# A decoder layer's tail: the combine and last LayerNorm of each token group are shared out over VectorE, ScalarE and GpSimd

## The chip, the core and the metric

The kernel runs on one core of a Trainium2 chip. The metric is the device time of one execution in microseconds (us). The time before is the median of three timed executions, 1153.72 us (1152.28 to 1155.21). The profile is of another single execution, which took 1151.77 us.

## The reference, cut to what matters

The layer works on 64 batches of 64 tokens of 128 features, 4096 token rows. Three stages stand one after another, and the last is a block with attention and a mixture of experts. The part in question is the end of it:

```python
# moe_ff: eight experts, two are kept for each token
probs = jax.nn.softmax(t @ w_gate, axis=-1)
tw, ti = lax.top_k(probs, TOP_K)
tw = tw / jnp.sum(tw, axis=-1, keepdims=True)
for e in range(N_EXPERTS):
    we = jnp.sum(jnp.where(ti == e, tw, 0.0), axis=-1)
    h = jax.nn.gelu(t @ w1[e] + b1[e]) @ w2[e] + b2[e]
    out = out + we[:, None] * h
# ...
x = _layernorm(x + _L0_ffn_ref(x, ...), axis=-1)      # (x - mean) / sqrt(var + eps)
```

So each token's output is (s - mean) / sqrt(var + eps) with s = x1 + share0 * first + share1 * second. Here first and second are the results of its two experts, and x1 already holds what must be added to them.

## The kernel before, in words

`moe_stage` is the last stage of the program. Its main part runs 39 blocks of 256 rows through the experts. GpSimd scatters the rows of results by indirect DMA into `mixed_scr` in device memory (L2014 and L2017), so that the two results of a token lie side by side. When all scatters have landed, the tail begins. It works on 8 groups (g = 0 to 7) of 512 tokens, that is 4 tiles (n = 0 to 3) of 128 tokens on 128 partitions, each 128 features wide.

In the tail each engine runs its own program in the written order, and semaphores tie them together:

- SyncE (its DMA queue is SP) loads group g into `mixed`, 512 KB, at L1991. There are four buffers, so the load of group g waits from g = 4 on for `combined` of group g - 4. Only after all eight loads does the same queue come to the eight stores of `fin` (L1994), each behind `o_ready` of its group. The store of group 0 therefore cannot be issued before `combined` of group 3.
- VectorE does, per group, four operations for share0 * first + x1, four for share1 * second + that (all L2192, into `acc`), the statistics (`moments`: L815, L820 and L823 write `stats`, `mean` and `var`), and then the normalisation of the group before (`finish(g - 1)`, which calls `normalise`, L836, into `fin`).
- GpSimd does one small power per group, var to the -0.5 (`root`, L829, into `rstd`).
- ScalarE and TensorE have nothing in the tail.

`acc`, `fin` and the statistics have two buffers each. From g = 2 on, `finish(g)` waits for the store of group g - 2 to have landed (`stored`), and the first add of group g waits for `o_ready` of group g - 2.

Of the kernel before, what the change touches and what calls it, by code (L numbers as in the profile page):

```python
# [31 lines left out]
ALU = mybir.AluOpType  # L32
ACT = mybir.ActivationFunctionType
AX = mybir.AxisListType

P = 128
B, S, D = 64, 64, 128
# [4 lines left out]
G = NTOK // GT  # L42
GB = GT // S
TILES = GT // P
# [51 lines left out]
def decoder_layer(nc, a, out):  # L96
    with ExitStack() as whole:
# [62 lines left out]
        w["dealt"] = [sem("dealt0"), sem("dealt1")]  # L160
        attend_stage(nc, a, w, scr, sem)
        moe_stage(nc, a, w, scr, out, sem)


# [676 lines left out]
def group_tiles(t, g):  # L841

    return t[:, bass.ds(g * TILES, TILES), :]
# [1064 lines left out]
def moe_stage(nc, a, w, scr, out, sem):  # L1908
# [3 lines left out]
    TL = 4  # L1912
# [3 lines left out]
    SPENT = G  # L1916
    y_out = [sem(f"mo_y_out{i}") for i in range(YR)]
    x_in, mixed_in, stored = w["stored"], w["stored"], w["kq_in"]
    rows_from, stored_from = 32, 16 * 2 * HD * NCH // 2
# [4 lines left out]
    def mixed_landed(g):  # L1924
        loads = (NB - 1 - g % TL) // XR + 1
        return rows_from + 16 * loads + 16 * (g // TL + 1)

    cols = w["cols"]
    with ExitStack() as ctx:
        def mem(name, shape, n=2, dt=F32):  # L1930
            return [ctx.enter_context(nc.sbuf_tensor(f"mo_{name}{i}", shape, dt)) for i in range(n)]

        def bank(name, shape, n):
            return [ctx.enter_context(nc.psum_tensor(f"mo_{name}{i}", shape, F32)) for i in range(n)]
# [17 lines left out]
        share, = mem("share", [P, 2, G * TILES], 1)  # L1952
# [5 lines left out]
        gel = mem("gel", [P, FC, BS])  # L1958
        y = mem("y", [P, WT, D], YR)
        mixed = mem("mixed", [P, TILES, 2, D], TL)  # L1960
        acc = mem("acc", [P, TILES, D])
        fin = mem("fin", [P, TILES, D])
        ps_x = bank("ps_x", [P, 512], 2)
        ps_h = bank("ps_h", [P, 512], FC)
        ps_y = bank("ps_y", [P, 512], 2)
        ln = LayerNorm(nc, ctx, sem, w, "mo_ln")
# [3 lines left out]
        def used(slot, j):  # L1970

            return 32 * (j // slot + 1)
# [26 lines left out]
        @block.gpsimd  # L1999
        def _(pool):  # L2000
            nc.gpsimd.iota(marks[:], pattern=[[BS, MOST]], base=0, channel_multiplier=0,
                           allow_small_or_imprecise_dtypes=True).then_inc(ruled, 1)
            nc.gpsimd.iota(block_no[:], pattern=[[1, NB]], base=0, channel_multiplier=0,
                           allow_small_or_imprecise_dtypes=True).then_inc(ruled, 1)
            nc.gpsimd.memset(below[:], 0.0).then_inc(ruled, 1)
            pool.wait_ge(ruled, SPENT + 3)
            for e in range(1, NE):
                nc.gpsimd.memset(below[:, e, 0:e], 1.0).then_inc(ruled, 1)
            for j in range(NB):
                pool.wait_ge(based, SPENT + j + 1)  # L2010
                if j >= YR:
                    pool.wait_ge(y_out[j % YR], used(YR, j - YR))
                ids = rows[j % XR][:, :, D:D + 1].rearrange("p n o -> p (n o)")
                nc.gpsimd.tensor_copy(where[j % YR][:], ids).then_inc(indexed, 1)  # L2014
                pool.wait_ge(indexed, SPENT + j + 1)
                for n in range(WT):
                    nc.gpsimd.indirect_dma_start(  # L2017
                        out=scr["mixed_scr"][:, :],
                        out_offset=bass.IndirectOffsetOnAxis(ap=where[j % YR][:, n:n + 1], axis=0),
                        in_=y[j % YR][:, n, :], in_offset=None,  # L2020
                        bounds_check=2 * NTOK - 1, oob_is_err=False).then_inc(y_out[j % YR], 16)
            for g in range(G):
                ln.root(pool, w["halfpow"], g % 2, g)

        @block.tensor
        def _(pe):
# [44 lines left out]
        @block.scalar  # L2071
        def _(act):
            nc.scalar.activation(ratio[:], w["margin"][:], ACT.Exp).then_inc(exped, 1)
            act.wait_ge(b1_turned, SPENT + 1)
            nc.scalar.copy(b1[:], ps_h[0][:, 0:NJ]).then_inc(b1_ready, 1)
            act.wait_ge(b1_ready, SPENT + 1)
            act.wait_ge(planned, SPENT + 1)

            def stage(j, e):
                if j >= 2:  # L2080
                    act.wait_ge(lifted, SPENT + (j - 1) * FC)
                nc.scalar.activation(wt_lo[j % 2][:], w["w1_lo"][:, bass.ds(e * FC, FC), :], ACT.Identity
                                     ).then_inc(w_low_in, 1)

            expert = act.value_load(plan[0:1, 0, 0:1], min_val=0, max_val=NE - 1)
            stage(0, expert)
            for j in range(NB):
                if j + 1 < NB:
                    following = act.value_load(plan[0:1, 0, j + 1:j + 2], min_val=0, max_val=NE - 1)
                    stage(j + 1, following)  # L2090
                for c in range(FC):
                    act.wait_ge(lifted, SPENT + j * FC + c + 1)
                    if j >= 2:
                        act.wait_ge(lowered, SPENT + j - 1)
                    nc.scalar.activation(gel[j % 2][:, c, :], ps_h[c][:, 0:BS], ACT.Gelu_apprx_tanh,  # L2095
                                         bias=b1[:, bass.ds(expert * FC + c, 1)]).then_inc(gelued, 1)
                expert = following

        @block.vector
        def _(dve):  # L2100
            def after(k):
# [30 lines left out]
                                           op0=ALU.mult, op1=ALU.add).then_inc(stepped, 1)  # L2132
# [42 lines left out]
                    add_base(j - 2, experts[j - 2])  # L2175
            add_base(NB - 1, experts[NB - 1])

            def finish(g):
                if g >= 2:
                    dve.wait_ge(stored[g % 2], stored_from + 16 * (g // 2))  # L2180
                ln.normalise(dve, acc[g % 2], fin[g % 2], g % 2, g).then_inc(o_ready, 1)

            for g in range(G):
                j = g % 2
                dve.wait_ge(mixed_in[g % TL], mixed_landed(g))
                if g >= 2:
                    dve.wait_ge(o_ready, SPENT + g - 1)
                for c in range(2):
                    for n in range(TILES):
                        t = g * TILES + n  # L2190
                        inp = w["x1"][:, t, :] if c == 0 else acc[j][:, n, :]
                        last = nc.vector.scalar_tensor_tensor(out=acc[j][:, n, :], in0=mixed[g % TL][:, n, c, :],  # L2192
                                                              scalar=share[:, c, t:t + 1], in1=inp, op0=ALU.mult, op1=ALU.add)
                    last.then_inc(begun if c == 0 else combined, 1)
                    dve.wait_ge(begun if c == 0 else combined, SPENT + g + 1)
                ln.moments(dve, acc[j], j, g)
                if g:
                    finish(g - 1)
            finish(G - 1)


# [21 lines left out]
```

## Time and profile before

| | us |
|---|---|
| median of three timed executions | 1153.72 |
| the profiled execution | 1151.77 |
| its span in the trace | 1150.0 |
| tail, from the first operation on loaded rows to the last normalisation's end | 1101.52 to 1144.56 |
| from there to the end of the span | 5.4 |
| busy in the whole span: VectorE | 823.0 (72%) |
| TensorE matmul | 793.5 (69%) |
| GpSimd | 574.2 (50%) |
| ScalarE | 486.6 (42%) |

The shares of busy time are means over stages with different limits. They say little about the tail, which is about 4% of the span; the rows further down are from the tail and, for operations that the tail does not have, from earlier stages. In all rows times are in us from the start of the span, except mean and minimum, median and maximum durations of one instruction, which are in ns.

### The profile page before, as it was taken

To read this page: it belongs to the slowest core of one execution; us is meant where nothing else is said; L and a number is where in the kernel's file an instruction comes from. 1 tells how busy PE (TensorE), PEld (TensorE's weight loads), DVE (VectorE), ACT (ScalarE), POOL (GpSimd) and SP (SyncE) were. 2 spreads that over 40 slices of the span, in tenths; PEclk is the share of its full clock that TensorE was granted. 3 is DMA by queue.
4 is the path that set the end of the run, shared out by engine and by line. 5 is a ranking of instruction groups with operands and counts; after the bars stand their busy time and mean duration, and the time that the engine had idled before them with its cause. 6 is when DMAs were issued, how large, how long until landed. Compare 5 with 4: busy or idle time off the path is not lost. (4 is left out here: it accounts for less than half of the span.)

```text
span 1150.0 us, 19184 instructions
## 1 busy us (share of the span) xinstructions
PE 793.5 (69%) x5756; PEld 617.5 (54%) x5756; DVE 823.0 (72%) x2119; ACT 486.6 (42%) x936; POOL 574.2 (50%) x680
## 2 busy tenths in 40 slices
PE   2766746667667669899993687878876308999900
PEld 1326713333346548677771466666665308999900
DVE  0995699999946657888885377888888415566457
ACT  1774345555533244444441254544443005666500
POOL 1301456666634368787775133244445733666621
PEclk9985558887885579999997698999999558999955
DMA  9961957866401063344500400000000112232152
GB/s 158 376 264 49 310 174 195 205 168 157 137 20 37 19 146 74 74 94 96 98 4 22 137 2 2 4 18 21 21 21 21 38 38 67 68 83 75 46 150 69
DMA packets 80886, 108.01 MB, mean 94 GB/s; under 512 B 18401, under 2 KB 47380, under 8 KB 78625
## 3 DMA queue, kind: packets, MB, share of 16 engines
q1 hardware_dynamic: 70496, 79.83, 27.5%
q0 software_dynamic: 6992, 26.92, 6.2%
q8 instruction: 43, 0.70, 0.3%
q10 hardware_dynamic: 3312, 0.21, 0.2%
q14 instruction: 43, 0.34, 0.1%
HBM read 73.60 MB, written 34.24 MB: 94 GB/s over the span
## 5 line engine op out<-in xcount | busy, mean ns | idle before, releaser
L1241 POOL TENSOR_TENSOR xa_hid_lo<-xa_hid,xa_hid_hi 128x512 fp32r<-128x512 f32 x96 | 134.5, 1418 | 50.9 <-ACT xa_hid_hi L1171 50.7
L1171 ACT ACTIVATE xa_hid_hi<-xa_hid 128x512 fp32r<-128x512 f32 x128 | 79.9, 632 | 116.2 <-DVE xa_hid L1208 115.8
L695 POOL TENSOR_TENSOR qs<-state,qrep 128x512 f32<-128x512 f32 x64 | 80.6, 1270 | 67.3 <-PE ps_o L749 41.7
L1208 DVE SCALAR_TENSOR_TENSOR xa_hid<-xa_ps_h,xa_gates 128x512 f32<-128x512 f32 x128 | 85.3, 685 | 35.8 <-PE xa_ps_h L1116 28.6
L2017 POOL DMA_INDIRECT mixed_scr<-mo_y,mo_where x78 | 76.7, 983 | 42.5 <-POOL mo_where L2014 29.5
L760 PE MATMUL ps_g<-wsel,esel 128*16 128x512 f32 x64 | 43.7, 772 | 77.4 <-POOL wsel L703 77.3
L749 PE MATMUL ps_o<-qs,ident 128*128 128x256 f32 x256 | 80.3, 462 | 0.0
L645 ACT ACTIVATE state<-ps_state 128x256 f32<-128x256 f32 x128 | 42.2, 381 | 89.3 <-DVE ps_work L719 86.0
L749 PEld LDWEIGHTS ps_o<-qs,ident 128*128 128x128 f32 x256 | 55.3, 230 | 43.8 <-issue 34.3
L2095 ACT ACTIVATE mo_gel<-mo_ps_h,mo_b 128x256 f32<-128x256 f32 x156 | 61.5, 474 | 39.2 <-PE mo_ps_h L2049 39.2
L2058 PE MATMUL mo_ps_y<-bT,mo_gel 128*128 x624 | 75.9, 275 | 0.0
L1529 PE MATMUL at_ps_s<-at_kx,at_qx 128*128 128x256 f32 x256 | 73.9, 440 | 0.8 <-DVE at_prob L1781 0.8
L2058 PEld LDWEIGHTS mo_ps_y<-bT,mo_gel 128*128 128x128 f32 x624 | 73.0, 192 | 0.0
L1681 ACT ACTIVATE at_pT<-at_ps_p 128x512 f32<-128x512 f32 x64 | 34.8, 594 | 74.1 <-PE at_ps_p L1539 74.1
L1114 PE MATMUL xa_ps_o<-xa_hid_hi,xa_pout 128*128 128x512 f32 x128 | 52.2, 407 | 14.3 <-DVE xa_hid_lo L1213 12.5
L1529 PEld LDWEIGHTS at_ps_s<-at_kx,at_qx 128*128 128x128 f32 x256 | 54.9, 225 | 10.8 <-DVE at_prob L1781 1.2
L1114 PE MATMUL xa_ps_h<-xa_x_hi,xa_pin 128*128 128x512 f32 x128 | 52.2, 408 | 10.2 <-DVE xa_hid L1208 6.6
L1779 DVE TENSOR_REDUCE at_top<-at_ps_s 128x16 f32<-128x1024 f32 x32 | 38.9, 1217 | 24.6 <-PE at_ps_s L1529 24.6
L829 POOL TENSOR_TENSOR at_ln_rstd<-at_ln_var,halfpow 128x4 f32<-128x4 f32 x8 | 8.4, 1044 | 92.4 <-DVE at_ln_var L823 92.4
L760 PEld LDWEIGHTS ps_g<-wsel,esel 128*16 128x16 f32 x64 | 3.8, 99 | 93.2 <-POOL wsel L703 76.7
L1115 PE MATMUL xa_ps_h<-xa_x_lo,xa_pin 128*128 128x512 f32 x128 | 51.3, 401 | 0.0
L1116 PE MATMUL xa_ps_h<-xa_x_hi,xa_pin 128*128 128x512 f32 x128 | 51.1, 399 | 0.0
(278 smaller groups left out, 2385.3 us busy)
## 6 DMA issues: line engine op xcount, KB each, us to landing
slots_scr<-empty_rows POOLq DMA_DIRECT2D x17, 1056.0 KB, 22.9
krep<-k_scr SPq DMA_DIRECT2D x64, 256.0 KB, 4.7
qrep<-q_scr SPq DMA_DIRECT2D x64, 256.0 KB, 7.2
xa_gates<-gate_scr SPq DMA_DIRECT2D x8, 2048.0 KB, 14.2
mo_rows<-slots_scr SPq DMA_DIRECT2D x39, 132.0 KB, 2.3
mo_mixed<-mixed_scr SPq DMA_DIRECT2D x8, 512.0 KB, 4.0
k_scr<-kT SPq DMA_DIRECT2D x8, 256.0 KB, 9.2
q_scr<-qT SPq DMA_DIRECT2D x8, 256.0 KB, 9.6
```

What stands on the lines that cost most here:

```text
L695: nc.gpsimd.tensor_tensor(qs[hc % 2][:, :, t % HC, :], kept[t % 2][:], qrep[c % 2][:, :, t % CH, :], ALU.mult).then_inc(qs_made, 1)
L749: last = nc.tensor.matmul(ps_o[hc % 2][:, 0:HC * B], w["ident"][:], qs[hc % 2][:, i, :, :].rearrange("p t b -> p (t b)"), start=(i == 0), ...
L1114: nc.tensor.matmul(out, w_hi[:, m, :], o_hi, start=start, stop=False)
L1115: nc.tensor.matmul(out, w_hi[:, m, :], o_lo, start=False, stop=False)
L1116: return nc.tensor.matmul(out, w_lo[:, m, :], o_hi, start=False, stop=stop)
L1171: nc.scalar.activation(hid_hi[m % NS][:], hid[m % NB][:], ACT.Identity).then_inc(high, 1)
L1208: nc.vector.scalar_tensor_tensor(out=hid[m % NB][:], in0=ps_h[m % NB][:], scalar=0.0, in1=gates[j][:, m // XC, :], op0=ALU.max, op1=ALU.mu ...
L1241: nc.gpsimd.tensor_tensor(hid_lo[m % NS][:], hid[m % NB][:], hid_hi[m % NS][:].bitcast(F32), ALU.subtract).then_inc(low_pool, 1)
L1529: last = nc.tensor.matmul(ps_s[u % 2][:, b * 2 + hp, :, :].rearrange("p r s -> p (r s)"), qx[j][:, u * UB + b, 2 * hp:2 * hp + 2, :].rearr ...
L2017: nc.gpsimd.indirect_dma_start(out=scr["mixed_scr"][:, :], out_offset=bass.IndirectOffsetOnAxis(ap=where[j % YR][:, n:n + 1], axis=0), in_ ...
L2058: last = nc.tensor.matmul(ps_y[j % 2][:, n * P:(n + 1) * P], gel[j % 2][:, c, n * P:(n + 1) * P], w["w2"][:, bass.ds((e * FC + c) * D, D)] ...
L2095: nc.scalar.activation(gel[j % 2][:, c, :], ps_h[c][:, 0:BS], ACT.Gelu_apprx_tanh, bias=b1[:, bass.ds(expert * FC + c, 1)]).then_inc(gelue ...
```

## The change

The work of a group is shared out over three engines. The arithmetic is the same up to rounding and the form of the last step: instead of (acc - mean) * rstd it is acc * rstd + centre, with centre = -mean * rstd.

- ScalarE: `part` = share0 * first, four activations with a scale column per partition; and `fin` = acc * rstd + centre, four activations with a scale column and a bias column. In program order it does the scaling of g, then `finish(g - 1)`.
- GpSimd: `begin_sum(g)`, one add of 128x512, part = part + x1; then the power as before; then `centre` = minus_mean * rstd, 128x4. In program order `begin_sum(g + 1)` stands ahead of the power and the `centre` of g.
- VectorE: four operations for acc = share1 * second + part, the statistics as before, and one small -mean.
- SyncE: nothing changes.

```diff
@@ gpsimd @@
+            def begin_sum(g):
+                pool.wait_ge(scaled, g + 1)
+                nc.gpsimd.tensor_tensor(part[g % 2][:], part[g % 2][:], group_tiles(w["x1"], g), ALU.add).then_inc(begun, 1)
+
+            begin_sum(0)
             for g in range(G):
+                if g + 1 < G:
+                    begin_sum(g + 1)
                 ln.root(pool, w["halfpow"], g % 2, g)
+                pool.wait_ge(negated, g + 1)
+                pool.wait_ge(ln.rstd_done, g + (1 + ln.before))
+                if g >= 2:
+                    pool.wait_ge(o_ready, SPENT + g - 1)
+                nc.gpsimd.tensor_tensor(centre[g % 2][:], minus_mean[g % 2][:], ln.rstd[g % 2][:], ALU.mult).then_inc(centred, 1)
@@ scalar @@
+            def finish(g):
+                act.wait_ge(centred, g + 1)
+                if g >= 2:
+                    act.wait_ge(stored[g % 2], stored_from + 16 * (g // 2))
+                for n in range(TILES):
+                    last = nc.scalar.activation(fin[g % 2][:, n, :], acc[g % 2][:, n, :], ACT.Identity,
+                                                bias=centre[g % 2][:, n, :], scale=ln.rstd[g % 2][:, n, :])
+                last.then_inc(o_ready, 1)
+
+            act.wait_ge(weighed, SPENT + 3)
+            for g in range(G):
+                act.wait_ge(mixed_in[g % TL], mixed_landed(g))
+                if g >= 2:
+                    act.wait_ge(combined, SPENT + g - 1)
+                for n in range(TILES):
+                    t = g * TILES + n
+                    last = nc.scalar.activation(part[g % 2][:, n, :], mixed[g % TL][:, n, 0, :], ACT.Identity,
+                                                scale=share[:, 0, t:t + 1])
+                last.then_inc(scaled, 1)
+                if g:
+                    finish(g - 1)
+            finish(G - 1)
@@ vector @@
-            def finish(g):
-                if g >= 2:
-                    dve.wait_ge(stored[g % 2], stored_from + 16 * (g // 2))
-                ln.normalise(dve, acc[g % 2], fin[g % 2], g % 2, g).then_inc(o_ready, 1)
-
             for g in range(G):
                 j = g % 2
                 dve.wait_ge(mixed_in[g % TL], mixed_landed(g))
+                dve.wait_ge(begun, SPENT + g + 1)
                 if g >= 2:
                     dve.wait_ge(o_ready, SPENT + g - 1)
-                for c in range(2):
...
+                for n in range(TILES):
+                    t = g * TILES + n
+                    last = nc.vector.scalar_tensor_tensor(out=acc[j][:, n, :], in0=mixed[g % TL][:, n, 1, :],
+                                                          scalar=share[:, 1, t:t + 1], in1=part[j][:, n, :],
+                                                          op0=ALU.mult, op1=ALU.add)
+                last.then_inc(combined, 1)
+                dve.wait_ge(combined, SPENT + g + 1)
                 ln.moments(dve, acc[j], j, g)
-                if g:
-                    finish(g - 1)
-            finish(G - 1)
+                nc.vector.tensor_scalar(minus_mean[j][:], ln.mean[j][:, :, 0:1], -1.0, None, ALU.mult).then_inc(negated, 1)
```

ScalarE's order in the tail now, from the scaling of group 3 to the normalisation of group 4 (ScalarE had no row there). In the names of waits, `mo_centred` is `centred`, `mi_biased` is `combined`, `kq_stored` stands for the load of a group and `kq_in` for its store, `mi_x1_ready` is `o_ready`:

```order
L2131 ACTIVATE mo_part<-mo_mixed,mo_share 128x128 [waits mi_biased,kq_stored3]
L2131 ACTIVATE mo_part<-mo_mixed,mo_share 128x128 x3
L2120 ACTIVATE mo_fin<-mo_acc,mo_centre,mo_ln_rstd 128x128 [waits kq_in0,mo_centred]
L2120 ACTIVATE mo_fin<-mo_acc,mo_centre,mo_ln_rstd 128x128 x3
L2131 ACTIVATE mo_part<-mo_mixed,mo_share 128x128 [waits mi_biased,kq_stored0]
L2131 ACTIVATE mo_part<-mo_mixed,mo_share 128x128 x3
L2120 ACTIVATE mo_fin<-mo_acc,mo_centre,mo_ln_rstd 128x128 [waits kq_in1,mo_centred]
L2120 ACTIVATE mo_fin<-mo_acc,mo_centre,mo_ln_rstd 128x128 x3
```

The scaling of group 4 stands behind the normalisation of group 2, and the normalisation of group 3 behind both.

GpSimd's order at the end of the tail, before (one row for the eight powers):

```order
L829 TENSOR_TENSOR mo_ln_rstd<-mo_ln_var,halfpow 128x4 [waits ln_var_done] x8
```

and now, the first two groups:

```order
L2028 TENSOR_TENSOR mo_part<-mo_part,x 128x512 [waits mo_scaled] x2
L829 TENSOR_TENSOR mo_ln_rstd<-mo_ln_var,halfpow 128x4 [waits ln_var_done]
L2039 TENSOR_TENSOR mo_centre<-mo_minus_mean,mo_ln_rstd 128x4 [waits ln_rstd_done,mo_negated]
L2028 TENSOR_TENSOR mo_part<-mo_part,x 128x512 [waits mo_scaled]
L829 TENSOR_TENSOR mo_ln_rstd<-mo_ln_var,halfpow 128x4 [waits ln_var_done]
L2039 TENSOR_TENSOR mo_centre<-mo_minus_mean,mo_ln_rstd 128x4 [waits ln_rstd_done,mo_negated]
```

A power that stood alone now has the add of the next group ahead of it and a multiply behind it.

## Rows read from the trace of the kernel before

**Rows 1.** Busy time of each engine in the last five periods (windows view).
```profile
1122.30:1144.60 22.30, 0.00 (x0) 0.00 (x0) 21.06 (x96) 0.00 (x0) 4.18 (x4) 0.50 0.19 55
```
**Rows 2.** VectorE, one period (timeline): start, duration, engine, line, operation, output<-inputs, count.
```profile
1132.19 1.12 DVE L836 TENSOR_SCALAR mo_fin<-mo_acc,mo_ln_mean,mo_ln_rstd 128x128 f32<-128x128 f32 x4
1133.41 1.14 DVE L2192 SCALAR_TENSOR_TENSOR mo_acc<-mo_mixed,mo_share,x 128x128 f32<-128x128 f32 x4
1134.58 1.14 DVE L2192 SCALAR_TENSOR_TENSOR mo_acc<-mo_mixed,mo_share,mo_acc 128x128 f32<-128x128 f32 x4
1135.76 0.87 DVE L815 BATCH_NORM_STATS2 mo_ln_stats<-mo_acc 128x6 f32<-128x128 f32 x4
...
1137.08 0.17 DVE L823 TENSOR_SCALAR mo_ln_var<-mo_ln_mean 128x4 f32<-128x4 f32 x1
1137.16 1.11 DVE L836 TENSOR_SCALAR mo_fin<-mo_acc,mo_ln_mean,mo_ln_rstd 128x128 f32<-128x128 f32 x4
```
**Rows 3.** The first store, in the chain that ended last: start, duration, what.
```profile
1117.53 0.36 SPq L1991
1117.89 0.04 issue
1117.94 4.28 DMA out_dram<-mo_fin
```
**Rows 4.** Beginning and end of the tail (timeline).
```profile
1101.52 1.14 DVE L2192 SCALAR_TENSOR_TENSOR mo_acc<-mo_mixed,mo_share,x 128x128 f32<-128x128 f32 x4 [10.83 <-DMA mo_mixed<-mixed_scr]
...
1105.27 1.13 DVE L2192 SCALAR_TENSOR_TENSOR mo_acc<-mo_mixed,mo_share,x 128x128 f32<-128x128 f32 x4
1105.45 1.07 POOL L829 TENSOR_TENSOR mo_ln_rstd<-mo_ln_var,halfpow 128x4 f32<-128x4 f32 x1 [9.50 <-DVE mo_ln_var L823]
...
1122.24 1.11 DVE L836 TENSOR_SCALAR mo_fin<-mo_acc,mo_ln_mean,mo_ln_rstd 128x128 f32<-128x128 f32 x4 [3.21 <-DMA out_dram<-mo_fin]
...
1142.30 1.05 POOL L829 TENSOR_TENSOR mo_ln_rstd<-mo_ln_var,halfpow 128x4 f32<-128x4 f32 x1 [3.92 <-DVE mo_ln_var L823]
1143.45 1.11 DVE L836 TENSOR_SCALAR mo_fin<-mo_acc,mo_ln_mean,mo_ln_rstd 128x128 f32<-128x128 f32 x4 [0.20 <-POOL mo_ln_rstd L829]
```
**Rows 5.** ScalarE, other stages (groups by shape): count | busy us, mean ns.
```profile
L373 ACT ACTIVATE conv<-ps_p,cols,taps 128x512 f32<-128x512 f32 x24 | 18.8, 783 | 0.0
L371 ACT ACTIVATE pad<-ps_p,cols 128x512 f32<-128x512 f32 x24 | 16.7, 694 | 14.0 <-DVE vT L393 11.1 <-PE ps_p L347 2.9
L1675 ACT ACTIVATE at_vx<-at_ps_m 64x128 f32<-64x128 f32 x64 | 13.9, 265 | 7.9 <-PE at_ps_m L1520 7.5
L364 ACT ACTIVATE xT<-ps_t 128x512 f32<-128x512 f32 x8 | 4.9, 616 | 11.1 <-PE ps_t L336 11.1
```
**Rows 6.** ScalarE, four activations in a row (timeline).
```profile
649.77 0.88 ACT L1675 ACTIVATE at_vx<-at_ps_m 64x128 f32<-64x128 f32 x4 [2.17 <-PE at_ps_m L1520]
...
1041.18 1.57 ACT L2095 ACTIVATE mo_gel<-mo_ps_h,mo_b 128x256 f32<-128x256 f32 x4 [1.06 <-PE mo_ps_h L2049]
```
**Rows 7.** GpSimd, other stages (groups by shape).
```profile
L695 POOL TENSOR_TENSOR qs<-state,qrep 128x512 f32<-128x512 f32 x64 | 80.6, 1270 | 67.3 <-PE ps_o L749 41.7 <-ACT state L645 25.5
L1414 POOL TENSOR_SCALAR at_hh<-at_hh 128x4 f32<-128x4 f32 x8 | 2.1, 266 | 0.7
L1414 POOL TENSOR_SCALAR at_hx<-at_hx 128x4 f32<-128x4 f32 x8 | 1.8, 230 | 0.6
```
**Rows 8.** Hand-overs in the attention stage: ScalarE to GpSimd, and GpSimd to itself (timeline).
```profile
662.75 0.78 ACT L1656 ACTIVATE at_h1T<-at_ps_m,cols 128x512 f32<-128x512 f32 x1
663.59 0.61 POOL L1451 COPY at_h1T<-at_h1T 128x512 f32<-128x512 f32 x1 [23.37 <-ACT at_h1T L1656]
...
741.76 1.27 POOL L1391 TENSOR_TENSOR x<-at_h,x 128x512 f32<-128x512 f32 x1
742.99 0.25 POOL L1420 TENSOR_TENSOR at_rank_in<-at_rank_in,region 128x32 f32<-128x32 f32 x1
743.32 0.32 POOL L1422 TENSOR_TENSOR at_slot<-at_pick,at_rank_in 128x64 f32<-128x64 f32 x1
```
**Rows 9.** VectorE and GpSimd side by side (lines by themselves): duration ns minimum/median/maximum.
```profile
L534 DVE TENSOR_TENSOR kT<-kT,sc_rb x8: 691/692/1773, 105.4 to 138.4; 128x512 f32 x6, 128x512 f32<-128x512 f32 x2
L516 POOL TENSOR_TENSOR vT<-vT,sc_rb x8: 1262/1717/1767, 105.4 to 138.4; 128x512 f32 x6, 128x512 f32<-128x512 f32 x2
L2192 DVE SCALAR_TENSOR_TENSOR mo_acc<-mo_mixed,mo_share,x x32: 340/346/352, 1101.5 to 1139.2; 128x128 f32<-128x128 f32 x32
```

More of the change, by code:

```diff
@@ L1960, in moe_stage @@
         mixed = mem("mixed", [P, TILES, 2, D], TL)
+        part = mem("part", [P, TILES, D])
         acc = mem("acc", [P, TILES, D])
+        minus_mean = mem("minus_mean", [P, TILES, 1])
+        centre = mem("centre", [P, TILES, 1])
         fin = mem("fin", [P, TILES, D])
+        scaled, negated, centred = (sem("mo_" + n) for n in ("scaled", "negated", "centred"))
         ps_x = bank("ps_x", [P, 512], 2)
@@ L2185, in _ @@
                 dve.wait_ge(mixed_in[g % TL], mixed_landed(g))
+                dve.wait_ge(begun, SPENT + g + 1)
                 if g >= 2:
                     dve.wait_ge(o_ready, SPENT + g - 1)
-                for c in range(2):
[L2189 to L2195, printed above, removed]
+                for n in range(TILES):
[5 more added lines that the diff above has]
+                dve.wait_ge(combined, SPENT + g + 1)
                 ln.moments(dve, acc[j], j, g)
-                if g:
-                    finish(g - 1)
-            finish(G - 1)
+                nc.vector.tensor_scalar(minus_mean[j][:], ln.mean[j][:, :, 0:1], -1.0, None, ALU.mult).then_inc(negated, 1)
 _OUT_SHAPE = (64, 64, 128)
```

## The prediction, made before the changed kernel had run

> **What bounds the kernel now.** The change touches only the tail, so I read the tail alone. First the busy time of the engines in its second part: VectorE is busy for 21.06 of 22.30 us, GpSimd for 4.18 us, ScalarE for nothing [rows 1]. VectorE is the bound there. Then the timeline gives the period: one normalisation starts at 1132.19 and the next at 1137.16, 4.97 us, filled by 1.1 us of normalising, two times 1.14 us of combining, and the statistics [rows 2]. Third, the chain of waits shows the one interruption. The last load goes out at 1117.53, when the combine of group 3 is done, and only behind it the first store, issued at 1117.94 and landed 4.28 us later, at 1122.22 [rows 3]. The normalisation of group 2 starts at 1122.24 [rows 4]; from it on the tail is four periods of 4.97 and a close, in which power and normalisation of group 7 stand alone and end at 1143.45 + 1.11 = 1144.56 [rows 4]. Behind that, 5.4 us of store and program end don't change.
>
> **What VectorE gives away.** Four combines and four normalisations, 1.14 and 1.11 us, leave its period. From the start of the second combine to the end of the variance it takes 2.67 us (1134.58 to 1137.25) [rows 2]. The new -mean is one more operation like the 0.17 us of the variance row. So VectorE needs some 2.9 us per group, and if it were still the bound the tail would shrink. I look at what else must happen between one group and the next.
>
> **The ring that the new order makes.** ScalarE does the scaling of g + 1 only after the normalisation of g - 1. GpSimd does the add of g + 1 before the power and centre of g. And the normalisation of g needs centre of g. So, group after group: normalise g - 1 (ScalarE), scale g + 1 (ScalarE), add g + 1, power g, centre g (GpSimd), normalise g (ScalarE). Nothing in it can overlap, although each engine is idle half the time. Its terms:
>
> - Scaling, four activations of 128x128 with a scale column. Four without any column take 0.88 us [rows 6]. A column costs about 0.09 us each: 616 ns without, 694 with one, 783 with two [rows 5]. 0.88 + 4 x 0.093 = 1.25 us. Bounds: 0.88 (the column is free in a row of four) and 1.57, four of twice the width with one column [rows 6].
> - Normalising, with two columns: 0.88 + 8 x 0.093 = 1.62 us; bounds 0.88 and 1.57 + 0.37 = 1.94. The next activation follows with an overlap of about 0.06 us, since four of 265 ns make 0.88 [rows 5, 6].
> - The add of 128x512 on GpSimd: 1.27 us, with 1.23 from its start to the next instruction's [rows 7, 8]. Bounds 1.26 and 1.77 [rows 9].
> - The power: 1.05, as now [rows 4]. Centre is 128x4; the like took 0.23 to 0.27 for one input [rows 7]; I take 0.20 to 0.30 and in the sum 0.22.
> - Hand-overs: ScalarE to GpSimd 0.06; GpSimd to itself behind a semaphore 0.08 (742.99 + 0.25 to 743.32) [rows 8]; GpSimd out 0.10 (1143.35 to 1143.45) [rows 4].
>
> Ring: 1.62 - 0.06 + 1.25 + 0.06 + 1.23 + 1.05 + 0.08 + 0.22 + 0.10 = 5.55 us, against 4.97. VectorE's 2.9 us for g lie inside it: they begin at the end of the add of g, and the power of g is asked for only a whole ring later. Between the bounds the ring is 4.4 to 6.8 us.
>
> **The two engines at one port.** In an earlier stage VectorE's operation with two inputs in SBUF took 692 ns by the median and 1773 once, and GpSimd's add, alone 1262, took 1717 by the median beside it [rows 9]: whichever starts second waits for the other. In the ring the large add meets an idle VectorE, but not at the start: the add of group 1 and VectorE's first combine both want to begin at about 1104.1. By that row the combine comes 1.08 us late (1773 - 692). I put 1.08 in the sum; the other end is 0.
>
> **The tail, step by step.** The first rows have landed at 1101.5 [rows 4]. Scaling 0 ends 1102.77, add 0 at 1104.10, combine and variance of group 0 (0.1 hand-over, 1.08 port, 2.67) at 1107.95; power, centre and hand-overs (0.09 + 1.05 + 0.08 + 0.22 + 0.10) 1109.49; normalisation 0 ends 1111.11, normalisation 1 a ring later, 1116.66. Scaling 3 ends 1117.85, add 3 at 1119.18, combine 3 (1.14) at 1120.42, against 1117.53 before. So the first store lands at 1122.22 + 2.89 = 1125.11. Normalisation 2 could begin at 1116.66 + 5.55 - 1.62 = 1120.59 and must wait for that; it ends 1126.75. Four rings: 1148.95 for normalisation 6. The last group closes with no add behind it: from the end of add 7 it is 0.1 + 2.67 + 0.09 + 1.05 + 0.08 + 0.22 + 0.10 + 1.62 = 5.93, where normalisation 6 takes 1.05 + 0.08 + 0.22 + 0.10 + 1.62 - 0.04 = 3.03 from the same point; 2.90 more, 1151.85. Before it was 1144.56, so the tail is 7.3 us longer: 2.9 by the late first store and 0.5 by a longer normalisation in it, 4 x 0.58 = 2.3 by the rings, 1.6 by the close (2.90 against 1.33, from 1122.24 + 1.11 + 4 x 4.97 = 1143.23 to 1144.56).
>
> Against the profiled execution this is 1151.77 + 7.3 = 1159.1 us. The median of the timed runs stands 1.95 us above it, so what a median will show is **1161.0 us**, 0.6% slower.
>
> **A rule that speaks for more.** Beside the power of group 0, which began at 1105.45 in the midst of combines, no combine took over 352 ns [rows 4, 9]; a small GpSimd operation did not hold VectorE up. The Trainium skill (SBUF — State Buffer, section SBUF: two separate sides) says that a VectorE operation with two SBUF inputs and a GpSimd operation that reads SBUF share an exclusive lock on a port, so that whichever starts first blocks the other for its whole instruction, small or large. With that rule the trace agrees for the large add (1717 ns and 1773 ns) and not for the power (352 ns at most); taken at its word it would give the first rival below.
>
> **Rivals.**
>
> - The power holds the port. After each add GpSimd starts the power of g - 1 about 0.14 us before VectorE starts the combine of g. If the combine then waits until the power ends, 1.05 - 0.14 = 0.9 us, it counts twice, at combine 3 (the first store) and at group 7: 1161.0 + 1.8 = 1162.8. Against it is the row above. The Trainium skill's rule of the shared port (SBUF — State Buffer) would make this so. Chance 0.06.
> - The ring is heavier, 6.0 to 6.8 us: columns cost more in sequence, or centre with its three waits takes longer. Five rings enter the end (one before combine 3, four after), so +0.45 to +1.25 each gives 1163.3 to 1167.3. Chance 0.12.
> - Not slower: the columns are free in a row of four. Both ScalarE terms become 0.88 and the ring 5.55 - 0.74 - 0.37 = 4.44, under the 4.97 of before. Then scaling 0 ends 1102.40, normalisation 0 at 1110.00, normalisation 1 at 1114.44, combine 3 at 1117.83; the first store lands 1122.52, normalisation 2 ends 1123.42, normalisation 6 at 1141.18 and the last at 1144.08, 0.5 us before the 1144.56 of now: 1153.2, and 1152.1 without the port's 1.08, no change. The place is the same ring, and the point from which it decides is a ring of 5.55 - 3.8 / 5 = 4.8 us, below which the result is within 0.3%. For it: four in a row overlap somewhat. Against it: four with one column and 256 wide make 1.57 [rows 6], and half the width takes some 0.1 off each, not the 0.17 that this needs. Chance 0.08.
> - The ring does not close: ScalarE and GpSimd run ahead and VectorE, at 2.9 us, is the bound. Combine 0 starts at 1105.28, combine 3 ends at 1115.1, the first store lands at 1119.8, normalisation 2 ends 1121.4, and five periods of 2.9 end at 1135.9, 8.7 us early: 1145.0. This would need the order of instructions to be other than I read it. Chance 0.04.
>
> **How the numbers follow.** My forecast, ring 5.1 to 6.0 with or without the port's 1.08 us, has 0.70; its own range is 1157.7 to 1163.3 (five rings of -0.45 to +0.45, and -1.08). The range of 8 in 10 takes in part of the heavy and of the light case: 1155.5 to 1164.5. About 0.3%, 3.5 us, is what a measurement of this kernel tells from no change. Slower by more: 0.69 + 0.06 + 0.12 and nothing of the light ring, 0.87; within: the light case and a rest, 0.09; faster: 0.04.
>
> **What would show it.** In the profile after, normalisations on ScalarE should follow each other at 5.5 us, the add of g + 1 starting right behind the scaling, GpSimd's wait for ScalarE and ScalarE's for GpSimd being the large ones, and VectorE idle for some 2.6 us per group behind an add on GpSimd. The first store should be issued near 1121, and normalisation 2 wait for it some 4.5 us. The first combines should be long, or the add of group 1 be. Wrong would be: a ring under 5.1 (then four activations of 1.25 and 1.62 are the term at fault), VectorE without idle time, or a loss that lies outside 1101 to 1150.

## The result, and the profile after

| | kernel before | changed kernel |
|---|---|---|
| median of 18 timed executions, us | 1152.03 (1148.54 to 1155.35) | 1157.64 (1153.70 to 1161.71) |
| ratio to before | | 1.0047 (95%: 1.0032 to 1.0061) |
| span of the profiled execution | 1150.0 | 1153.2 |
| first operation on loaded rows, in the trace | 1101.52 | 1097.94 |
| end of the last normalisation | 1144.56 | 1148.20 |
| tail, the difference of the two | 43.04 | 50.26 |

The changed kernel is slower by 5.6 us in the medians; the ratio times 1152 gives 5.4, with an interval of 3.7 to 7.0 us. The tail is 7.22 us longer. In this one profile it also began 3.6 us earlier, though no instruction ahead of the tail was changed; that is taken up at the end of the experiments.

The timeline of the changed kernel, from the normalisation of group 3 to that of group 4 (columns as in rows 2; the numbers of the lines have shifted with the edit), stands here with the rows of the ring alone:

```profile
1127.21 1.65 ACT L2120 ACTIVATE mo_fin<-mo_acc,mo_centre,mo_ln_rstd 128x128 f32<-128x128 f32 x4 [2.68 <-POOL mo_centre L2039]
...
1128.77 1.26 ACT L2131 ACTIVATE mo_part<-mo_mixed,mo_share 128x128 f32<-128x128 f32 x4
1130.11 1.26 POOL L2028 TENSOR_TENSOR mo_part<-mo_part,x 128x512 f32<-128x512 f32 x1 [2.93 <-ACT mo_part L2131]
1131.32 1.02 POOL L829 TENSOR_TENSOR mo_ln_rstd<-mo_ln_var,halfpow 128x4 f32<-128x4 f32 x1
1131.45 1.14 DVE L2225 SCALAR_TENSOR_TENSOR mo_acc<-mo_mixed,mo_share,mo_part 128x128 f32<-128x128 f32 x4 [2.76 <-POOL mo_part L2028]
1132.47 0.20 POOL L2039 TENSOR_TENSOR mo_centre<-mo_minus_mean,mo_ln_rstd 128x4 f32<-128x4 f32 x1
...
1132.71 1.65 ACT L2120 ACTIVATE mo_fin<-mo_acc,mo_centre,mo_ln_rstd 128x128 f32<-128x128 f32 x4 [2.68 <-POOL mo_centre L2039]
```

Read it as a relay. Normalise, scale, add, power, centre, normalise: each starts within 0.13 us of the end of the one before, on whichever engine it is, and from one normalisation to the next it is 5.50 us here and 5.49 in the mean of four. The combine on VectorE is the one row that stands beside the ring and not in it. VectorE had been idle for 2.76 us when it began. In [rows 2] the same stretch was filled by VectorE's own rows, with gaps of 0.10 us at most, 4.97 us.

The waits of the changed kernel in the tail say the same in sums (who waited, for whom: us in total, times, longest):

```profile
DVE mo_acc L2225 <- POOL mo_part L2028: 35.3, 7, 13.6
POOL mo_part L2028 <- ACT mo_part L2131: 29.5, 8, 7.7
ACT mo_fin L2120 <- POOL mo_centre L2039: 19.9, 7, 5.3
...
ACT mo_fin L2120 <- DMA out_dram<-mo_fin: 7.4, 1, 7.4
```

Three engines wait for each other in turn. None of them comes near to being full, as the busy times from the first store's landing to the end show (columns: window, length, busy time of PE, PEld, VectorE, ScalarE and GpSimd, clock, DMA share, GB/s; it answers to [rows 1], where VectorE was busy for 94%):

```profile
1121.70:1148.20 26.50, 0.00 (x0) 0.00 (x0) 10.50 (x60) 14.54 (x40) 10.94 (x14) 0.50 0.16 52
```

ScalarE is busy for 55% of it, VectorE for 40%, GpSimd for 41%. Start and end of the tail in the timeline of the changed kernel, which answer to [rows 3, 4]:

```profile
1097.94 1.28 ACT L2131 ACTIVATE mo_part<-mo_mixed,mo_share 128x128 f32<-128x128 f32 x4 [14.38 <-DMA mo_mixed<-mixed_scr]
...
1100.68 2.15 DVE L2225 SCALAR_TENSOR_TENSOR mo_acc<-mo_mixed,mo_share,mo_part 128x128 f32<-128x128 f32 x4 [13.61 <-POOL mo_part L2028]
1100.74 1.42 POOL L2028 TENSOR_TENSOR mo_part<-mo_part,x 128x512 f32<-128x512 f32 x1 [0.17 <-ACT mo_part L2131]
...
1117.29 31.31 SPq L1998 DMA_DIRECT2D out_dram<-mo_fin  x8
...
1121.72 1.65 ACT L2120 ACTIVATE mo_fin<-mo_acc,mo_centre,mo_ln_rstd 128x128 f32<-128x128 f32 x4 [7.44 <-DMA out_dram<-mo_fin]
...
1146.55 1.65 ACT L2120 ACTIVATE mo_fin<-mo_acc,mo_centre,mo_ln_rstd 128x128 f32<-128x128 f32 x4 [1.22 <-POOL mo_centre L2039]
```

VectorE's first combine, beside GpSimd's second add, takes 2.15 us in place of 1.14. It began 0.06 us ahead of that add; its second instruction is the long one, 1351 ns. The first store is issued 19.35 us after the first operation (16.42 before), and the normalisation of group 2 waits for it: its centre was ready at 1116.97 (1116.73 + 0.20 + 0.04), so by 4.75 us.

What follows the tail is not quite the same either. From the end of the last normalisation to the end of the span it is 5.4 us before and 5.0 us in the changed kernel. SyncE's wait for TensorE at the end of the program has the difference, in the kernel before and then in the changed one:

```profile
SPq L1929 <- PEq L1929: 2.8, 1, 2.8
```

```profile
SPq L1929 <- PEq L1929: 2.4, 1, 2.4
```

So from the first operation on loaded rows to the end of the span the changed kernel takes 6.8 us more (55.26 against 48.48).

### The profile page after: what moved, and what is told of

Read it like the earlier page. It is cut to its first block and busy times, and to the rows that moved or that the text cites. A ratio compares the mean times of both kernels' runs of the same rounds, so it can differ in the third digit from the quotient of the medians.

```text
span 1153.2 us, 19225 instructions
## 1 busy us (share of the span) xinstructions
PE 797.9 (69%) x5756; PEld 623.1 (54%) x5756; DVE 802.7 (70%) x2063; ACT 509.1 (44%) x1000; POOL 585.9 (51%) x696
## 5 line engine op out<-in xcount | busy, mean ns | idle before, releaser
L1114 PE MATMUL xa_ps_o<-xa_hid_hi,xa_pout 128*128 128x512 f32 x128 | 52.7, 412 | 14.0 <-DVE xa_hid_lo L1213 12.6
L1116 PE MATMUL xa_ps_o<-xa_hid_hi,xa_pout 128*128 128x512 f32 x128 | 50.9, 398 | 0.0
```

The costliest lines, as they stand in the source:

```text
L1114: nc.tensor.matmul(out, w_hi[:, m, :], o_hi, start=start, stop=False)
L1116: return nc.tensor.matmul(out, w_lo[:, m, :], o_hi, start=False, stop=stop)
```

## The experiments

Theory: a ring through ScalarE and GpSimd, made by the order in which ScalarE does its two jobs, sets the pace at 5.5 us per group. To it come a port at the start, where GpSimd's add and VectorE's combine hold each other up, and a first store that both kernels wait for. Main rivals: GpSimd and ScalarE are simply too slow for this work; handing over between engines eats the gain; VectorE still sets the pace.

"Tail" below is always from the first operation on loaded rows to the end of the last normalisation, in the trace of that kernel. Time is the ratio to the kernel before with its 95% interval.

| kernel | tail, us | against 43.04 | ratio of times (95%) | times 1152, us |
|---|---|---|---|---|
| changed | 50.26 | +7.2 | 1.0047 (1.0032 to 1.0061) | +5.4 |
| changed, once more | 50.38 | +7.3 | 1.0081 (1.0055 to 1.0107) | +9.3 |
| changed, ScalarE two groups ahead | 34.71 | -8.3 | 0.9929 (0.9906 to 0.9952) | -8.2 |
| changed, stores among the loads | 45.50 | +2.5 | 1.0016 (0.9999 to 1.0032) | +1.8 |
| changed, add 1 behind combine 0 | 49.42 | +6.4 | one execution | |
| changed, statistics twice | 51.81 | +8.8 | one execution | |
| changed, one more power | 55.35 | +12.3 | one execution | |
| only the normalisation moved | 38.70 | -4.3 | 0.9946 (0.9928 to 0.9965) | -6.2 |
| only scaling and first add moved | 41.80 | -1.2 | 0.9988 (0.9971 to 1.0004) | -1.4 |
| before, stores among the loads | 39.76 | -3.3 | 0.9966 (0.9947 to 0.9984) | -3.9 |
| changed, all three edits | 29.56 | -13.5 | 0.9888 (0.9862 to 0.9913) | -12.9 |

### ScalarE's order alone

The same instructions and buffers; ScalarE scales group g + 2 ahead of the normalisation of g.

```diff
-            for g in range(G):
+            def scale(g):
...
                 last.then_inc(scaled, 1)
-                if g:
-                    finish(g - 1)
-            finish(G - 1)
+
+            scale(0)
+            scale(1)
+            for g in range(G):
+                if g + 2 < G:
+                    scale(g + 2)
+                finish(g)
```

> The changed kernel with one edit: ScalarE scales group g + 2 ahead of the normalisation of g, not g + 1 ahead of that of g - 1 in a closed ring. Same instructions, same buffers. Ring theory: the ring opens, the periods after the first store are set by VectorE (2.9 us) or by it and the port shared with GpSimd (up to 3.9 us), no longer 5.49; the tail is 35 to 40 us (before 43.0), the time 3 to 8 us under before. Rival (GpSimd and ScalarE are simply too slow with their own work, or handing over between engines costs what was lost): periods stay above 4.97, the time stays above before.

Measured: tail 34.71 us, just under the 35 to 40 expected, and ratio 0.9929. The same work in another order is 15.5 us faster in the tail than the changed kernel, and 8.3 us faster than the kernel before. In the timeline of this kernel, the rows from the scaling of group 6 on:

```profile
1120.56 1.26 ACT L2131 ACTIVATE mo_part<-mo_mixed,mo_share 128x128 f32<-128x128 f32 x4
...
1122.12 1.26 POOL L2028 TENSOR_TENSOR mo_part<-mo_part,x 128x512 f32<-128x512 f32 x1
1122.21 1.65 ACT L2120 ACTIVATE mo_fin<-mo_acc,mo_centre,mo_ln_rstd 128x128 f32<-128x128 f32 x4 [0.39 <-POOL mo_centre L2039]
...
1123.76 1.26 ACT L2131 ACTIVATE mo_part<-mo_mixed,mo_share 128x128 f32<-128x128 f32 x4
1123.98 1.14 DVE L2229 SCALAR_TENSOR_TENSOR mo_acc<-mo_mixed,mo_share,mo_part 128x128 f32<-128x128 f32 x4 [0.43 <-ACT mo_fin L2120]
...
1124.95 1.65 ACT L2120 ACTIVATE mo_fin<-mo_acc,mo_centre,mo_ln_rstd 128x128 f32<-128x128 f32 x4
1125.10 1.26 POOL L2028 TENSOR_TENSOR mo_part<-mo_part,x 128x512 f32<-128x512 f32 x1 [0.18 <-ACT mo_part L2131]
```

ScalarE's rows now touch each other (1.65, 1.26, 1.65), GpSimd adds while ScalarE normalises, and normalisations start 2.74 and 3.16 us apart in turn (2.96 in the mean of the last four). This settles it against both "too slow" and "handing over costs too much": every instruction and every hand-over of the changed kernel is still there. GpSimd's order, the add of g + 1 ahead of the power of g, is just as much a part of the ring; opening it there was not tried.

### VectorE's work and GpSimd's work made longer

Two kernels that each add about 1 us per group to one engine. The extra results go to a spare tile.

```diff
+                for n in range(TILES):
+                    nc.vector.bn_stats(spare[j][:, n, :], acc[j][:, n, :])
                 ln.moments(dve, acc[j], j, g)
```

> The changed kernel with VectorE's four statistics instructions of each group done twice (0.9 us more per group, ahead of the variance; the second result goes to a spare tile). Ring theory: VectorE has 2.7 us of idle time per group, so the periods stay 5.49 us and only group 0 and group 7, whose variance is waited for, pay 0.9 us each: tail 52.1 us. Rival (VectorE still sets the pace): 0.9 us in each of 8 groups, 57.5 us.

```diff
                     begin_sum(g + 1)
+                nc.gpsimd.tensor_tensor(spare[g % 2][:], w["ones"][:, 0:TILES], w["halfpow"][:, 0:TILES], ALU.pow)
                 ln.root(pool, w["halfpow"], g % 2, g)
```

> The changed kernel with one more power of 128x4 on GpSimd per group, between the add of the next group and the power of this one (its result goes to a spare tile). Ring theory: it is on the ring, 1.0 us more per period, in the five rings that enter the end; at groups 0 and 7 it hides behind the wait for VectorE: periods 6.5 us, tail 55.3 us. Rival (GpSimd, idle half of the time, has room): the tail stays 50.3 us.

Measured: 51.81 us with 0.9 us more on VectorE in all eight groups, 55.35 us with 1.0 us more on GpSimd. Normalisations in the timeline of the first, then of the second:

```profile
1131.04 1.65 ACT L2121 ACTIVATE mo_fin<-mo_acc,mo_centre,mo_ln_rstd 128x128 f32<-128x128 f32 x4 [2.68 <-POOL mo_centre L2040]
...
1136.53 1.65 ACT L2121 ACTIVATE mo_fin<-mo_acc,mo_centre,mo_ln_rstd 128x128 f32<-128x128 f32 x4 [2.68 <-POOL mo_centre L2040]
```

```profile
1132.36 1.65 ACT L2122 ACTIVATE mo_fin<-mo_acc,mo_centre,mo_ln_rstd 128x128 f32<-128x128 f32 x4 [3.79 <-POOL mo_centre L2041]
...
1138.97 1.65 ACT L2122 ACTIVATE mo_fin<-mo_acc,mo_centre,mo_ln_rstd 128x128 f32<-128x128 f32 x4 [3.80 <-POOL mo_centre L2041]
```

With longer work on VectorE the period stays 5.49 us; the 1.55 us more in the tail are 0.87 at the start (the first normalisation starts 8.90 us behind the first operation, 8.03 before the edit), 0.77 at the close (3.63 against 2.86 from the last but one end to the last) and 0.1 less for the store. With a longer GpSimd the period is 6.61. The ring has no slack at all, and VectorE is not in it. The expected values were 52.1 and 55.3. The second was met partly by luck: the ring grew by 1.12 us and not by 1.0, since the group's own power now runs beside the combine and takes 1.15 us, and the close was 0.60 us shorter (2.26 against 2.86).

### The first store

SyncE's order alone, in the changed kernel and in the one before:

```diff
-            for g in range(G):
-                if g >= TL:
-                    sp.wait_ge(combined, SPENT + g - TL + 1)
...
-            for g in range(G):
-                sp.wait_ge(o_ready, SPENT + g + 1)
...
+            for g in range(6):
+                load(g)
+            store(0)
+            load(6)
+            store(1)
+            load(7)
+            for g in range(2, G):
+                store(g)
```

> The changed kernel, only SyncE's order altered: the store of group 0 is issued behind the load of group 5, that of group 1 behind load 6, the rest behind load 7. Theory: the wait of normalisation 2 for the first store goes, it starts one ring (5.49 us) behind normalisation 1 instead of 10.25 us; the tail is 4.8 us shorter, 45.5 us, and the time 2 to 3 us above before; periods stay 5.49. Rival: the first store costs as much elsewhere (it delays the loads behind it), and less than 2 us is won.

> The kernel before with only SyncE's order altered: store of group 0 behind load 5, of group 1 behind load 6, the rest behind load 7. Theory: the 3.2 us that VectorE waits for the first store go, tail 39.9 us (before 43.0), time 3.2 us under before (0.3%). So the late first store is a cost of both kernels, of 3.2 us in one and 4.8 us in the other. Rival: a store among the loads delays a load that is needed soon, and less than 1.5 us is won.

Measured: tails 45.50 and 39.76 us, 4.76 and 3.28 less than without the edit; ratios 1.0016 and 0.9966. In time that is 1.8 us above before, where 2 to 3 were expected, and 3.9 under, where 3.2 were; both intervals take in the expected values. In the changed kernel with this order, the normalisations of groups 1 and 2 are a plain ring apart:

```profile
1111.19 1.65 ACT L2130 ACTIVATE mo_fin<-mo_acc,mo_centre,mo_ln_rstd 128x128 f32<-128x128 f32 x4 [2.69 <-POOL mo_centre L2049]
...
1116.68 1.65 ACT L2130 ACTIVATE mo_fin<-mo_acc,mo_centre,mo_ln_rstd 128x128 f32<-128x128 f32 x4 [2.68 <-POOL mo_centre L2049]
```

The wait is real and fully removable in both. It also says how much the change lost without it: 45.50 against 39.76 is 5.7 us, all of it ring, start and close.

### The port at the start

GpSimd's add of group 1 waits until VectorE's combine of group 0 is done:

```diff
+                if g == 0:
+                    pool.wait_ge(combined, SPENT + 1)
                 if g + 1 < G:
                     begin_sum(g + 1)
```

> The changed kernel; GpSimd's add of group 1 waits until VectorE's combine of group 0 is done. Theory (port): the combine of group 0 takes 1.14 us instead of 2.15 with one of its four at 1351 ns, everything behind comes 1.0 us earlier and the tail is 49.3 us. Rival (the long first combine is a first-use cost of its own): it stays 2.15 us and the tail 50.3.

Measured: tail 49.42 us, 0.84 less. The first combine in its timeline:

```profile
1102.68 1.14 DVE L2227 SCALAR_TENSOR_TENSOR mo_acc<-mo_mixed,mo_share,mo_part 128x128 f32<-128x128 f32 x4 [13.72 <-POOL mo_part L2028]
...
1103.89 1.26 POOL L2028 TENSOR_TENSOR mo_part<-mo_part,x 128x512 f32<-128x512 f32 x1 [1.34 <-DVE mo_acc L2227]
```

1.14 us and not 2.15: the long first combine was the add beside it, not a first-use cost. The 1.01 us arrive whole at the first normalisation, which starts 7.02 us behind the first operation in place of 8.03. From the issue of the first store to normalisation 2 it was 4.30 us in place of the changed kernel's 4.43, so 0.13 more was won. One ring, from the normalisation that started at 1122.57 to the one at 1128.36, gave 0.30 of it back: it took 5.79 us, since GpSimd stood still between power and centre:

```profile
1128.13 0.20 POOL L2041 TENSOR_TENSOR mo_centre<-mo_minus_mean,mo_ln_rstd 128x4 f32<-128x4 f32 x1 [0.43 <-issue]
```

So 1.01 + 0.13 - 0.30 = 0.84. For these 0.43 us the engine waited for nothing that the profile shows.

### Each half of the change by itself

Only the normalisation on ScalarE, with centre on GpSimd and -mean on VectorE, which keeps both combines. Against the kernel before, on GpSimd, ScalarE (where `finish` is that of the changed kernel) and VectorE:

```diff
                 ln.root(pool, w["halfpow"], g % 2, g)
...
+                nc.gpsimd.tensor_tensor(centre[g % 2][:], minus_mean[g % 2][:], ln.rstd[g % 2][:], ALU.mult).then_inc(centred, 1)
...
+            for g in range(G):
+                finish(g)
...
                 ln.moments(dve, acc[j], j, g)
-                if g:
-                    finish(g - 1)
-            finish(G - 1)
+                nc.vector.tensor_scalar(minus_mean[j][:], ln.mean[j][:, :, 0:1], -1.0, None, ALU.mult).then_inc(negated, 1)
```

> The kernel before with one half of the change: ScalarE normalises, GpSimd makes centre, VectorE makes -mean and does both combines as before. No ring closes, since nothing on ScalarE stands ahead of the next group's start. Theory: periods of 3.85 us (4.97 less the normalisation and its gap, 1.2, plus 0.08), first store still waited for; tail 38 to 39.5 us (before 43.0), time 3.5 to 5 us under before. Rival (each hand-over between engines costs more than VectorE saves): periods of 5 or more and a time at or above before.

Only the scaling on ScalarE and the first add on GpSimd; the normalisation is left on VectorE. Against the changed kernel, on GpSimd, ScalarE and VectorE (where `finish` is that of the kernel before):

```diff
-                nc.gpsimd.tensor_tensor(centre[g % 2][:], minus_mean[g % 2][:], ln.rstd[g % 2][:], ALU.mult).then_inc(centred, 1)
...
                 last.then_inc(scaled, 1)
-                if g:
-                    finish(g - 1)
-            finish(G - 1)
...
                 ln.moments(dve, acc[j], j, g)
-                nc.vector.tensor_scalar(minus_mean[j][:], ln.mean[j][:, :, 0:1], -1.0, None, ALU.mult).then_inc(negated, 1)
+                if g:
+                    finish(g - 1)
+            finish(G - 1)
```

> The changed kernel with the other half alone: ScalarE scales the first result and GpSimd adds the residual, VectorE adds the second result, takes the statistics and normalises as before. ScalarE never waits for a normalisation here, so the ring does not close. Theory: VectorE sets periods of 3.8 us (4.97 less 1.17), more by up to 1 us where GpSimd's add and a VectorE operation with two inputs hold each other at the port; tail 38 to 43 us, time 0 to 5 us under before. Rival: GpSimd's add is itself too slow or too late, VectorE waits for it at each group and periods are above 4.97.

Measured: 38.70 us and ratio 0.9946 for the first, 41.80 us and 0.9988 for the second. The first half's time is 6.2 us under before (4.0 to 8.3), where 3.5 to 5 were expected; the second's interval takes in no change. So each half alone shortens the tail, and only both together, in the order as written, lengthen it. The second half gains less than the 3.8 us periods would give. Its timeline shows why:

```profile
1129.42 1.26 POOL L2028 TENSOR_TENSOR mo_part<-mo_part,x 128x512 f32<-128x512 f32 x1
1129.47 2.14 DVE L2213 SCALAR_TENSOR_TENSOR mo_acc<-mo_mixed,mo_share,mo_part 128x128 f32<-128x128 f32 x4
...
1134.30 1.14 DVE L2213 SCALAR_TENSOR_TENSOR mo_acc<-mo_mixed,mo_share,mo_part 128x128 f32<-128x128 f32 x4
```

Here the add of the next group starts 0.05 us ahead of the combine in groups 2, 3, 5 and 6, and the combine takes 2.14 us instead of 1.14; the period is 4.83 us. At group 4, whose neighbour's add was done while VectorE waited for the first store, and at group 7, where no add is left, it is 1.14 again, and the period from normalisation 2 to 3 is 3.83. What the port costs is decided by which operations happen to meet.

### All three edits together

The changed kernel with ScalarE two groups ahead, the stores among the loads and the add of group 1 behind combine 0, each as in the diffs above.

> The changed kernel with all three edits: ScalarE scales two groups ahead, SyncE's stores stand among the loads, GpSimd's add of group 1 waits for combine 0. Theory, from the tails measured so far: 34.7 us with the order alone, less 4.6 us of wait for the first store, less 0.9 us at the port: 29.2 us, against 43.0 before; time 13 to 14 us under before (1.2%). Rival: with the wait gone, VectorE, GpSimd and ScalarE are all near their 2.8 us per group, and the port or the two buffers of acc hold the periods at 3.5 us or more: tail 32 us or more.

Measured: tail 29.56 us (29.2 expected), ratio 0.9888 (0.9862 to 0.9913), 1136.76 us by the median. It is the fastest kernel here, 1.1% under the one before and some 1.6% under the changed one (0.9888 / 1.0047). Rows of its timeline:

```profile
1119.12 1.26 POOL L2038 TENSOR_TENSOR mo_part<-mo_part,x 128x512 f32<-128x512 f32 x1
...
1119.20 1.65 ACT L2132 ACTIVATE mo_fin<-mo_acc,mo_centre,mo_ln_rstd 128x128 f32<-128x128 f32 x4 [0.20 <-POOL mo_centre L2051]
...
1120.75 1.26 ACT L2143 ACTIVATE mo_part<-mo_mixed,mo_share 128x128 f32<-128x128 f32 x4
1120.98 1.14 DVE L2241 SCALAR_TENSOR_TENSOR mo_acc<-mo_mixed,mo_share,mo_part 128x128 f32<-128x128 f32 x4 [0.28 <-ACT mo_fin L2132]
...
1122.21 1.65 ACT L2132 ACTIVATE mo_fin<-mo_acc,mo_centre,mo_ln_rstd 128x128 f32<-128x128 f32 x4 [0.19 <-POOL mo_centre L2051]
```

The period is 3.01 us, with ScalarE (2.82 us, all but the 0.19 of waiting) and VectorE (2.73, all but 0.28) nearly full. The combine still waits 0.28 us for a normalisation, since `acc` has two buffers; a third was not tried.

### The changed kernel once more

No edit.

> The changed kernel once more, unaltered, in five rounds against the one before. Theory (ring): the tail, from the first operation on loaded rows to the end of the last normalisation, is again 50.3 us against 43.0, periods of 5.49 us, and the time is 0.5 to 0.65% above before (5.6 to 7.3 us). Rival: something ahead of the tail got shorter by the 1.6 us that the medians lack; then the tail is the same 50.3, the time is again only 0.4 to 0.5% above, and the tail begins early again (1097.9 in the profile, 1101.5 before).

Measured: tail 50.38 us, ratio 1.0081. Neither theory was met exactly. The tail is the same as in the first profile, 50.3 us, and it began early again (1098.60); yet the time is 9.3 us above before (6.3 to 12.3), not 5.6. Over all traces of this study, whatever the kernel, the tail began between 1095.08 (the kernel before with the stores moved) and 1101.69 (the normalisation alone), with the same instructions ahead of it. So that start wanders by several us from one execution to the next. A shorter part ahead of the tail as an effect of the change is not supported.

The two measurements agree with each other and with the traces. Their intervals, 3.7 to 7.0 and 6.3 to 12.3 us, have 6.3 to 7.0 in common. From the first operation on loaded rows to the end of the span, the two traces of the changed kernel take 6.8 and 6.9 us more than the trace of the one before: 7.2 and 7.3 in the tail, less 0.4 behind it. Both lie in that common part. Why the first median came out 1.2 us under this is not shown; its interval allows for it.

## Why the prediction was right, and where it missed

Each step of the tail, in us behind the first operation on loaded rows (1101.52 in the prediction, 1097.94 in the trace):

| step | predicted | measured |
|---|---|---|
| end of normalisation 0 | 9.59 | 9.68 |
| end of combine 3 | 18.90 | 18.92 |
| first store landed | 23.59 | 23.76 |
| end of normalisation 2 | 25.23 | 25.43 |
| ring | 5.55 | 5.49 |
| end of normalisation 6 | 47.43 | 47.40 |
| end of normalisation 7 | 50.33 | 50.26 |

- The mechanism was right: the prediction named the ring, the late first store and the port ahead of the run, and the experiments altered each by itself. By the trace the 7.2 us are 3.1 for the later landing of the first store, 0.5 for the longer normalisation behind it, 2.1 for four rings and 1.5 for the close; forecast were 2.9, 0.5, 2.3 and 1.6.
- That the end of normalisation 7 fits to 0.07 us is partly luck: normalisation 2 ended 0.20 us later than forecast, and the four rings gave 0.23 back and the close 0.04.
- The ring was read from the order of instructions, and its terms from rows of other stages [rows 5 to 8]. Scaling took 1.26 to 1.28 us (1.25 in the sum), normalising 1.65 (1.62), the add 1.26 (1.27), the power 1.02 (1.05), centre 0.20 (0.22). The hand-over from GpSimd to ScalarE took 0.04 us and not the 0.10 taken from GpSimd to VectorE, and the one from power to centre 0.13 and not 0.08. The sum takes 0.093 us for a column, where [rows 5] give 0.078 and 0.089; from scaling to normalising one more column cost 0.10. These misses are small and of both signs. The bounds of 4.4 to 6.8 us were far wider than was needed.
- VectorE was forecast to idle for some 2.6 us per group: 2.76. Normalisation 2 was forecast to wait for the store for some 4.5 us: 4.75.
- The port's 1.08 us at the first combine, taken from one maximum in an earlier stage [rows 9], was 1.01, and the experiment with the delayed add took it away. "Whichever starts second waits for the other" is too simple: the combine began first and was held, from the second of its four instructions on.
- The rival in which the power holds the port is refuted. In the ring the power starts 0.13 us ahead of every combine and runs on for 0.9 us; the combine takes 1.14 us all the same. The rule of the Trainium skill (SBUF — State Buffer, SBUF: two separate sides) that named this lock is borne out for the add (2.15 and 2.14 us) and not, in these traces, for the power.
- The rivals with a lighter ring, a heavier ring and no ring are refuted by the period of 5.49 us. The last of them, with VectorE at 2.9 us per group and 1145.0, is close to what the kernel becomes if ScalarE's order is altered: 2.96 us and 1142.14 by the median.
- The step that missed is the one from the tail to the time, in two of its terms. The prediction put 7.3 us on top of a median of three runs, 1153.7, by adding "1.95 us" to the profiled execution. With 18 runs the median of before is 1152.03, so 1.7 of the 3.4 us by which 1161.0 is too high come from that offset. The other 1.7 is the difference between a forecast of 7.3 and a measured 5.6. Of it 0.4 stands behind the tail: "5.4 us of store and program end don't change" was wrong, they became 5.0. For the rest, 1.3 us, no cause is shown; the interval of the ratio allows for it. The measured 1157.64 lies inside the range of 8 in 10, and just under the forecast's own range, which began at 1157.7.

## What to carry to other kernels

Work moved to idle engines can lengthen a stage if the engines' program orders keep the next group from starting before the last one is finished. Write down the chain of one group across all engines, add the rule "in program order" for each engine, and look for a closed loop from group g to g + 1: its length is a lower bound on the period, however idle the engines are (here 5.49 us, with no engine over 55% busy). If an engine does an early and a late job for the same stream, put the early job of a later group ahead of the late job. Here ScalarE scaled two groups ahead, as many as `part` has buffers, and that one change of order took 15.5 us off a tail of 50.3.

A queue that does all loads and then all stores makes the first store wait for the last load. With two output buffers that wait comes back to the engine that fills them, here 3.3 us in one kernel and 4.8 us in the other.

## What the runs showed of the hardware

- Four activations of 128x128 in a row, from and to SBUF, took 1.26 to 1.28 us with a scale column and 1.65 with a scale and a bias column. That is 0.29 and 0.39 us from one to the next, so one more column costs 0.10 us also in a row.
- GpSimd's add of 128x512, when it starts within 0.06 us of VectorE's combine with two inputs in SBUF, holds it for 1.0 to 1.1 us, whichever of the two is ahead: 2.14 us with the add 0.05 ahead (1129.47, only scaling and first add moved), 2.15 with the combine 0.06 ahead (1100.68 in the changed kernel) and 2.24 with the combine 0.04 ahead (1103.74, statistics twice). One of the four combine instructions then takes 1351 to 1455 ns instead of 346. GpSimd's power of 128x4, as long as 1.02 us, holds it for nothing measurable. The other way round the power is a little longer when a combine is already under way: 1.15 us at 1104.44 in the changed kernel and in the ring of the kernel with one more power, 1.02 in the plain ring.
- The start of the tail, behind stages that were not touched, differed by up to 6.6 us between the traces (1095.08 to 1101.69), and 18 timed runs of the kernel before spread over 6.8 us. For a change confined to one stage, the length of that stage in the trace repeated within 0.12 us (50.26 and 50.38), while the medians of the changed kernel, 1157.64 of 18 runs and 1159.61 of 5, lay 2.0 us apart.
- In three of the traces GpSimd stood still once for 0.43 us that the profile puts down to nothing but "issue", each time at another place of the tail (1128.13 with the add delayed, 1131.27 with the normalisation alone moved, 1115.95 with all three edits). In a ring without slack 0.30 us of it came through to the end. Its cause was not found.
